# Taking the matmuls on zeros out of the scan stage and the second feed-forward part

### What does this kernel compute?

```python
x = x + 0.5 * ffn(layernorm(x))      # first feed-forward part
x = x + attn(layernorm(x))           # gated scan
x = x + 0.5 * ffn(layernorm(x))      # second feed-forward part, same weights

# ffn: four experts of 256 -> 256 -> 256, top 2 of 4 by gate score, softmax weights
h   = relu(ln(x @ W1[e] + b1[e]) * g1 + be1)
out = ln(h @ W2[e] + b2[e]) * g2 + be2

# attn: x of (4, 1024, 256)
q, k, v, a, g = xn @ wq, xn @ wk, xn @ wv, xn @ wa, xn @ wg
a = sigmoid(abs(a)) * exp(1j * angle(a))
y = associative_scan(y[t] = a[t] * y[t-1] + k[t] * v[t])   # along 1024 tokens
y = (q * real(y) * silu(g)) @ wo
```

### What does the change do?

The two helpers `warm_scan` and `warm_second` and their 15 calls are taken out, 120 matmuls in all, with the two waits that their first calls held. The five groups of the setup stay. Nothing else is changed, but for blank lines at the head of the file.

```diff
-        def warm_scan(pe, i):
-            if i == 0:
-                pe.wait_ge(S["relu"], 8 * BLOCKS)
-            keep_busy(pe, TB[0])
-
-        def warm_second(pe, i):
-            if i == 0:
-                pe.wait_ge(A["xadd"], BLOCKS - FIRST_OWN)
-            keep_busy(pe, AB)
...
             project_k(pe, 1)
             project_ai(pe, 1)
-            warm_scan(pe, 0)
             z_transpose(pe, 2)
             project_v(pe, 1)
-            warm_scan(pe, 1)
             project_ar(pe, 2)
...
             project_q(pe, 2)
-            warm_scan(pe, 2)
             project_g(pe, 2)
...
             project_v(pe, 3)
-            warm_scan(pe, 3)
-            warm_scan(pe, 4)
-            warm_scan(pe, 5)
-            warm_scan(pe, 6)
-            warm_scan(pe, 7)
             out_product(pe, 2)
-            warm_scan(pe, 8)
-            warm_scan(pe, 9)
-            warm_scan(pe, 10)
-            warm_scan(pe, 11)
-            warm_scan(pe, 12)
-            warm_scan(pe, 13)
             x_transpose(pe, 4)
             project_q(pe, 3)
...
             x_transpose(pe, 5)
-            warm_second(pe, 0)
             gate_scores(pe, 5)
```

### What does the profiler show before the change?

How to read it: one execution, slowest core, us unless ns; L and a number is a source line. 1 busy time by engine, 2 the same in 40 slices (tenths; PEclk the granted TensorE clock), 3 DMA queues, 4 the chain that set the end, 5 groups by cost and what they waited for, 6 DMA issues and landing times.

```text
span 229.3 us, 3541 instructions; the slowest of 8 cores (223.3 to 229.3 us)
## 1 busy us (share of the span) xinstructions
PE 183.0 (80%) x1113; PEld 145.3 (63%) x1113; DVE 191.9 (84%) x424; ACT 152.0 (66%) x459; POOL 91.5 (40%) x104
## 2 busy tenths in 40 slices
PE   5269679899899899898999564691296999999790
PEld 3256357577767577786888454691285867668580
DVE  3288749798998999999999988999999776856985
ACT  3362568876986798697967759467560246788742
POOL 6600000136587518169849640452405310000991
PEclk9958775999999999999999999798578899999978
DMA  5589400000000000000000000000000000000002
GB/s 149 132 222 324 144 1 3 0 0 0 3 0 3 3 0 0 1 3 0 1 3 0 1 3 0 0 0 0 0 3 0 0 1 0 4 0 0 3 23 69
DMA packets 6650, 6.30 MB, mean 27 GB/s; under 512 B 1066, under 2 KB 6504, under 8 KB 6632
## 3 DMA queue, kind: packets, MB, share of 16 engines
q1 hardware_dynamic: 6520, 6.06, 9.2%
q10 hardware_dynamic: 16, 0.01, 0.0%
q0 software_dynamic: 96, 0.01, 0.0%
HBM read 5.54 MB, written 0.52 MB: 26 GB/s over the span
## 4 chain that ended last, share of the span: by engine, by line
DVE 34%; PE 20%; issue 4%; ACT 3%; DVEq 1%; ACTq 0%
PE bank L246 6%; DVE x L541 5%; PE bank L247 4%; PE bank L248 4%; DVE kvb L803 4%; DVE phi L781 3%; DVE kvc L803 3%; DVE shared L508 2%; PE bank L373 2%; DVE sqa L776 2%; DVE phi L788 2%; DVE hT_hi L487 2%; DVE hT_lo L491 1%; DVE sqa L786 1%; ACT junk L573 1%
## 5 line engine op out<-in xcount | busy, mean ns | idle before, releaser
L573 ACT ACTIVATE junk<-bank 128x256 bf16<-128x256 f32 x96 | 35.9, 383 | 21.1 <-PE bank L338 13.0
L246 PE MATMUL bank<-w_hi,hT_hi 128*128 128x256 f32 x96 | 30.0, 313 | 0.0
L247 PE MATMUL bank<-w_lo,hT_hi 128*128 128x256 f32 x96 | 27.3, 285 | 0.0
L248 PE MATMUL bank<-w_hi,hT_lo 128*128 128x256 f32 x96 | 27.3, 285 | 0.0
L246 PE MATMUL bank<-w_hi,xT_hi 128*128 128x512 f32 x48 | 22.8, 475 | 3.5 <-ACT shared L590 3.5
L266 PE MATMUL bank<-zeros 128*128 128x256 bf16 x160 | 22.9, 307 | 2.4 <-POOL zeros L1120 2.4
L602 ACT ACTIVATE shared<-bank,cols 128x256 f32<-128x256 f32 x48 | 23.8, 566 | 1.2 <-PE bank L373 1.1
L246 PEld LDWEIGHTS bank<-w_hi,hT_hi 128*128 128x128 f32 x96 | 18.5, 193 | 6.1 <-issue 6.1
L626 POOL TENSOR_TENSOR shared<-shared,alpha 128x256 f32<-128x256 f32 x7 | 5.6, 801 | 40.0 <-DVE alpha L531 36.2
L266 PEld LDWEIGHTS bank<-zeros 128*128 128x128 bf16 x160 | 17.0, 110 | 6.1 <-POOL zeros L1120 2.4
L247 PE MATMUL bank<-w_lo,xT_hi 128*128 128x512 f32 x48 | 20.0, 417 | 0.0
(11 more groups left out here) (223 smaller groups left out, 571.0 us busy)
## 6 DMA issues: line engine op xcount, KB each, us to landing
shared<-in_L_ffn_W SPq DMA_DIRECT2D x8, 256.0 KB, 4.9
x<-in_x SPq DMA_DIRECT2D x4, 256.0 KB, 7.0
g2b<-in_L_ffn_g SPq DMA_DIRECT2D x1, 512.0 KB, 7.0
out_x<-x SPq DMA_DIRECT2D x4, 128.0 KB, 1.7
sqa<-in_L_attn_wa SPq DMA_DIRECT2D x1, 256.0 KB, 6.2
sqb<-in_L_attn_wa SPq DMA_DIRECT2D x1, 256.0 KB, 6.5
mag<-in_L_attn_wk SPq DMA_DIRECT2D x1, 256.0 KB, 6.7
phi<-in_L_attn_wv SPq DMA_DIRECT2D x1, 256.0 KB, 6.5
```

The source lines that it names most:

```text
L246: pe.matmul(out, lh, rh, start=first, stop=False, skip_group_check=True)
L247: pe.matmul(out, lh, rl, start=False, stop=False, skip_group_check=True)
L248: return pe.matmul(out, ll, rh, start=False, stop=last, skip_group_check=True)
L573: act.activation(junk[:, to + e, :], bank[:, e * D:(e + 1) * D], ACT.Square, accum_out=sums[:, e:e + 1]).then_inc(signal, 1)
```

### What were the times without the change?

| | before |
|---|---|
| time, median of 3 runs | 229.88 us (229.7 to 230.2) |
| span of the profiled execution, slowest core (2) | 229.3 us |
| spans of the eight cores | 223.3 (core 4) to 229.3 us (core 2) |
| mean granted TensorE clock of a core | 0.898 to 0.935 |
| TensorE busy, core 2 | 183.0 us, 80% |
| VectorE busy, core 2 | 191.9 us, 84% |
| ScalarE busy, core 2 | 152.0 us, 66% |
| matmuls on zeros (L266), all 160, core 2 | 22.9 us |

### What was predicted before the run?

The prediction took the path as serial, VectorE then TensorE, with TensorE nearly all of the chain of waits from 176.1 us, and the zeros only raising its clock. Sum: 229.9 + 1.0 + 0.3 = 231.2 us, range 229.2 to 233.4.

### Faster or slower?

Slower: a run takes 2.4% more time than it did.

The changed kernel takes 235.42 us (median of 4 runs, 234.62 to 236.64), the kernel before 229.79 us beside it: a ratio of 1.0243, 95% interval 1.0211 to 1.0275. It is slower by 5.6 us.

The account below looks back on a forecast made before the run.

Parts of the forecast that it names:

- two terms of the sum: Added to 229.9 us: 1.0 us for the slowest core at the second part's start, 0.3 us for the eight zeros.
- The zeros are on no path and taking them out frees no time: Scan stage: the 48 (6.17 us) are followed by 2.25 us idle before transposes waiting for VectorE's xf; removal frees nothing.
- The eight zeros near 191 us were counted with 0.3 us: They fill a wait; without them the clock may fall in a TensorE-bound stretch, some 1.7 us per core hit, 0.3 counted.
- At the start of the second part the clock would rise 4.3 us after TensorE's first work: Every core starts the second part at low clock, rising at 180.4 us; core 1 loses 2.1 us, core 2 0.5 us.
- 1 us for the slowest core: Second part's start: core 2 loses 0.5 us; with eight cores whose rises fall differently, the slowest loses rather 1 us.
- A slow core that is at the low clock already has little to lose: Start of second part: core 2's clock is already low, its rise comes only 0.9 us later, costing half, 0.5 us.
- The strongest way to the other side: Slow cores keep their rise, dips move off the path at the end; core 2's late one costs 1.5 us; time 228.9.
- from 176.1 us on nearly all of the chain of waits is TensorE: From the second part's start: first one projection, then the gate and layers of the second feed-forward part, bound by TensorE.

### Why was the prediction wrong?

The time rose by 5.6 us, from 229.8 to 235.4 us; the forecast was 231.2 us with a range up to 233.4 us. The direction and the mechanism (TensorE's clock) were right, two terms of the sum were far too small, and a third loss was not in it. The main cause of the outcome is that TensorE ran at 1.2 GHz in two places of the second feed-forward part, where the chain of waits goes through it: for 3.4 to 9.0 us after its start, and for 3.4 to 6.8 us from some point between 190 and 195 us on. On core 2, the slowest, the first cost 2.6 us and the second 3.1 us. In the kernel before, the clock was low for at most 3.4 us at the first place and not at all at the second.

- **The zeros are on no path and taking them out frees no time.** This held: with the 64 ahead of the first output product taken out alone the kernel took 230.41 us against 230.25 us. But a loss ahead of the second part was put at nothing. VectorE's stretch from block 2 to the start of the second part is 58.7 us on all eight cores before and on six of them after; on core 2 it grew by 1.2 us and on core 7 by 2.2 us, where the clock fell near 133 us. With the 64 out alone the same happened on three cores, and the time stayed the same; these three began the second part at the full clock, while core 2 of the changed kernel had this loss on top of the later ones.
- **The eight zeros near 191 us were counted with 0.3 us** (of 1.7 us on a core that the fall hits). This step failed, and it is the largest miss. With these eight taken out alone the kernel took 232.86 us, 2.6 us more; with them put back alone into the changed kernel it took 233.21 us. The fall is no rare event: it came on every core of the profiled executions of the changed kernel and of the kernel without these eight. It also lasts longer than the 3.4 us for which 1.7 us stands, if half of a low stretch is lost. On six of the eight cores it was 6.8 us, for example 191.8 to 198.7 us on core 0 of the changed kernel. The work right after the fall is gate scores of 4 and 8 columns and transposes, ahead of the wide products; whether that kept the clock down no run tested. On core 2 the chain of waits is TensorE alone from the end of the last `xT_lo` (VectorE's output that releases these gate scores, 194.0 us) to 216.7 us, so the last stretch, from there to the end, grew from 36.3 to 36.9 us to 37.9 to 39.7 us. The Trainium skill, in "TensorE: Matmul & The Clock Gate", section "HAM oscillation — how this bites in real kernels", prices throttled time at half of itself; as an estimate that makes 3.4 us of 6.8 us. The runs show 3.1 us on core 2, so the trace nearly agrees.
- **At the start of the second part the clock would rise 4.3 us after TensorE's first work**, a delay taken from one case, the first output product. This held on five of the eight cores (3.4 to 4.4 us after it) and failed on cores 2, 3 and 4, where it took 8.6 to 9.0 us. Core 2, the slowest, began at 175.0 us and had the full clock at 183.9 us. The loss there was 2.6 us in place of 0.5 us, and 1 us for the slowest core was too little: the 48 zeros alone are worth 1.1% (the ratio goes from 0.9999 with them to 1.0106 without them, the 64 being out and the 8 in). The slowest core of the kernel without the 48 had also lost 1.2 us near 133 us, and no run prices the two apart.
- **A slow core that is at the low clock already has little to lose.** This was the reasoning behind the small sum, and it failed. Before the change core 2's low stretch there lasted 3.4 us (176.1 to 179.5 us), the 48 zeros having filled most of the 8.4 us between the output product and the transposes. Without them it lasted 13.6 us (170.3 to 183.9 us), of which the 9 us from the transposes on count. That the 48 do this is shown on all cores of the profiled executions: in the three kernels that have them, the low stretch at the start of the second part is 3.4 us at most on every core; in the three where they are out or have 8 columns, it goes on for 3.4 to 9.0 us after the start. Low before and low after isn't the same: the length counts.
- **The strongest way to the other side, late dips that move off the path,** with 1.5 us for core 2's dip alone, happened in small and didn't help: core 3 and core 4 of the changed kernel have no dip near 220 us, and their last stretch is still 39.4 us, against 39.7 us on core 2 with one. In the kernel before the last stretch is 36.3 us on the three cores without a dip between 214 and 221 us and 36.5 to 36.9 us on the five with one, so such a dip costs 0.2 to 0.6 us, not 1.5. The reading behind it, that from 176.1 us on nearly all of the chain of waits is TensorE, was too strong: of the 53 us it is 34.

That the work and not the presence of the instructions counts is shown: with all 120 in place but 8 columns each, the ratio was 1.0241, as with none (1.0243). The two parts nearly add up: 1.0110 (the eight out alone) times 1.0106 (the 112 out, the eight in) is 1.0217, within the interval of the whole (1.0211 to 1.0275). What stays open is why some cores needed 9 us and others 3.4 to 4.4 us at the start of the second part. A rise of the clock in the wait goes with a late return: on core 2 it was up from 166.9 to 170.3 us and fell again, and all eight cores of the three kernels without the work of the 48 on which this happened needed 8.8 to 9.0 us. But it is not needed for one: on cores 3 and 4 of the changed kernel the clock was low without a break from 151.6 and 151.9 us, as on cores 0 and 1 from 154.3 and 154.0 us, and they needed 8.6 us against 3.4 and 3.5 us. No run was made to set this apart.

### What carries over to other kernels?

Count filler matmuls by where TensorE bounds next, not by how many there are: 8 in a wait of 1.4 us ahead of a TensorE-bound stretch were worth 2.6 us, 48 ahead of another about 2.5 us (1.1%), and 64 in stretches that VectorE mostly bounds nothing, as long as the 48 stayed. Before such fillers are taken out, read for all cores how long the clock stays down, not only whether it is down. And a filler has to do real work: the same instructions with 8 columns did nothing for the time.

### What did the runs show of the hardware?

- A wait of only 1.41 us, following 0.66 us of transposes, was enough for the granted clock to fall from 2.4 to 1.2 GHz (192.68 to 194.09 us on core 2 of the changed kernel), when the engine had been busy for 4 us before them. It fell on all eight cores there and in the kernel without the last eight zeros. With eight matmuls of 256 columns in that wait (1.04 us, 0.54 us left idle) it didn't fall on any core.
- After the fall the clock stayed low for 3.4 to 6.8 us, though TensorE was busy nearly all the time.
- At 1.2 GHz a stretch of TensorE on the chain takes close to twice as long: the matmuls of 512 columns start 0.43 us apart in place of 0.23 us, and the eight transposes of a step took 1.97 in place of 1.09 us.
- A low clock in a stretch that VectorE bounds cost nothing: on core 0 of the changed kernel it was low without a break from 154.3 to 178.2 us, and the way to the start of the second part at 174.7 us took 58.7 us as in the kernel before.
